# The list of whole expert tiles moved from VectorE to GpSimd in a one-core attention and mixture-of-experts kernel

**Trace summary.** The page is one execution under the profiler, slowest core; times in us unless marked ns, Lnnn a source line. Parts: engine busy times, 40 slices in busy tenths (PEclk is TensorE's granted clock), DMA queues, the critical chain, the costliest instruction groups (busy, mean ns, idle before and its releaser), DMA issues.

```text
span 482.5 us, 21953 instructions
## 1 busy us (share of the span) xinstructions
PE 441.0 (91%) x7770; PEld 328.5 (68%) x7771; DVE 408.6 (85%) x1426; ACT 284.1 (59%) x823; POOL 336.3 (70%) x460
## 2 busy tenths in 40 slices
PE   3899999999999999999999999778999999999980
PEld 2456656565656566566666565458999999999980
DVE  5499999999999999999999999785778877777771
ACT  3567666765676666667666666426555565556640
POOL 2444577678877877887877788455778877676773
PEclk9999999999999999999999999799999999999996
DMA  6734233533343334334434433257889998888810
GB/s 201 191 65 103 66 85 76 122 74 91 79 108 90 85 91 108 87 83 97 100 85 90 108 78 74 49 136 239 248 219 262 260 265 238 233 239 239 232 40 0
DMA packets 85470, 64.36 MB, mean 133 GB/s; under 512 B 41506, under 2 KB 73060, under 8 KB 85376
## 3 DMA queue, kind: packets, MB, share of 16 engines
q1 hardware_dynamic: 68736, 28.45, 25.3%
q10 hardware_dynamic: 12288, 26.05, 19.8%
q0 software_dynamic: 4352, 8.60, 5.0%
HBM read 49.18 MB, written 14.34 MB: 132 GB/s over the span
## 4 chain that ended last, share of the span: by engine, by line
PE 61%; ACT 13%; DVE 9%; issue 6%; DMA 5%; ACTq 2%; SPq 1%; POOL 1%; POOLq 0%; DVEq 0%
PE T L485 13%; PE S L475 12%; ACT k_own L951 8%; PE T L400 8%; PE M L414 5%; PE S L390 5%; PE M L358 5%; ACT prob_t L942 3%; PE M L449 2%; PE M L448 2%; PE S L378 2%; PE M L445 2%; DVE neg_max L575 2%; PE M L422 2%; DMA k_rows<-v_own 2%
## 5 line engine op out<-in xcount | busy, mean ns | idle before, releaser
L976 ACT ACTIVATE hidT<-S,w_tile 128x128 f32<-128x128 f32 x284 | 81.2, 368 | 56.0 <-PE S L475 53.4
L951 ACT ACTIVATE k_own<-k_pad,cf_sb 128x256 f32<-128x256 f32 x256 | 108.7, 503 | 2.4 <-POOL k_pad L1061 2.4
L942 ACT ACTIVATE prob_t<-T 128x512 f32<-128x512 f32 x128 | 69.6, 595 | 51.9 <-PE T L400 51.8
L1121 POOL DMA_INDIRECT out<-done_rows,token_i x71 | 71.6, 1009 | 19.1 <-issue 15.6
L575 DVE TENSOR_REDUCE neg_max<-S 128x16 f32<-128x1024 f32 x64 | 77.6, 1212 | 3.0 <-PE S L390 3.0
L485 PE MATMUL T<-w_sb,hidT 128*128 x568 | 77.0, 278 | 2.2 <-ACT hidT L976 1.6
L1088 POOL DMA_INDIRECT routed_rows<-row,place_i x64 | 68.8, 1075 | 13.8 <-issue 11.3
L581 DVE TENSOR_TENSOR below_max<-S,neg_max 128x1024 f32<-128x1024 f32 x64 | 77.7, 1214 | 0.1
L475 PE MATMUL S<-rowsT,w_tile 128*128 128x128 f32 x568 | 75.8, 276 | 0.0
L1074 POOL TENSOR_TENSOR rstd<-veps,cf_sb 128x1 f32<-128x1 f32 x64 | 36.3, 568 | 55.3 <-DVE veps L615 55.0
L485 PEld LDWEIGHTS T<-w_sb,hidT 128*128 128x128 f32 x568 | 69.0, 192 | 4.1 <-issue 3.3
(11 more groups left out here) (120 smaller groups left out, 706.4 us busy)
## 6 DMA issues: line engine op xcount, KB each, us to landing
w_tile<-w_with_b ACTq DMA_DIRECT2D x71, 322.0 KB
v_own<-k_rows SPq DMA_DIRECT2D x128, 72.0 KB, 2.4
rows_in<-routed_rows SPq DMA_DIRECT2D x71, 66.0 KB
k_rows<-v_rows SPq DMA_DIRECT2D x32, 144.0 KB, 2.9
xT<-x_turned SPq DMA_DIRECT2D x32, 128.0 KB, 2.8
x_in<-in_x SPq DMA_DIRECT2D x32, 128.0 KB, 3.5
out<-done_rows,token_i POOLq DMA_INDIRECT x71, 4.1
routed_rows<-row,place_i POOLq DMA_INDIRECT x64, 2.9
```

Source lines behind the costliest of these rows:

```text
L942: act.activation(prob_t[:, u % 2, 4 * half:4 * half + 4].rearrange("p n q -> p (n q)"), T[:, half], ACT.Exp, scale=SCALE).then_inc(prob_re ...
L951: ins = act.activation(k_own[:, b % 2, h, SEG:], k_pad[:, b % 2, SEG:], ACT.Identity, scale=cfs("own8")[:, h:h + 1])
L976: ins = act.activation(hidT[:, j % 2, c * P:(c + 1) * P], S[:, j % 2, c * P:(c + 1) * P], ACT.Gelu, bias=w1_tile[:, j % W1_RING, FF + c:FF ...
L1121: nc.gpsimd.indirect_dma_start(out=out_rows, out_offset=bass.IndirectOffsetOnAxis(ap=token_i[:, j:j + 1], axis=0), in_=done_rows[:, j], in ...
```

**Timings so far.**

- median of 3 runs: 483.89 us (483.22 to 485.6)
- the profiled execution, its own time and its span: 484.77 us, 482.5 us
- busy, share of the span: PE 91%, DVE 85%, POOL 70%, ACT 59%
- the ten microseconds before 300 us: DVE 9.69, PE 9.46, POOL 8.01, ACT 6.28 busy
- GpSimd, a 128x1 operation of L1077; the 128x1 power of L1074: 0.19 us; 0.57 us
- DMA from issue to landing, medians: v_own<-k_rows 2.4 us, k_rows<-v_rows 2.9 us

**Reference program.**

```python
x = layernorm(x + attention(x, Wq, Wkv, Wo, bo, Wo0, bo0))
expert_id = argmax(x @ wr + br)                      # one of 8 for each of 8192 rows
h = gelu(x @ w1[expert_id] + b1[expert_id])          # 128 -> 512
y = h @ w2[expert_id] + b2[expert_id]                # 512 -> 128
out = layernorm(x + y)
```

**Modification.** The chain of 13 VectorE operations on one partition goes. GpSimd makes the same list with one tile per partition (the counts by rounding in place of comparisons, the sums by halving), in two parts, at the heads of its units 57 and 59. SyncE stores the 40 x 3 numbers to DRAM and loads them back onto one partition, behind the loading of the values of batch 30. ScalarE issues the weights of tiles 0 to 3 behind the exponentials of units 62 and 63, where they stood ahead of them.

```diff
-        tile_e_i, tile_w1_i, tile_row_i = (sb(n, [1, TILES], I32) for n in ("tile_e_i", "tile_w1_i", "tile_row_i"))
+        tile_i = sb("tile_i", [1, TILES, 3], I32)
+        tile_e_i, tile_w1_i, tile_row_i = (tile_i[:, :, i] for i in range(3))
...
                 if b == BATCHES - 1:
-                    sp.wait_ge(full_ready, 1)
+                    sp.wait_ge(full_ready, 16)
...
                 place_v(b)
+                if b == BATCHES - 2:
+                    sp.wait_ge(full_set, 1)
+                    sp.dma_start(whole_rows, whole_i[0:FULL_TILES, :]).then_inc(full_out, 16)
+                    sp.wait_ge(full_out, 16)
+                    sp.dma_start(tile_i[:, 0:FULL_TILES], whole_rows.unsqueeze(0)).then_inc(full_ready, 16)
...
-                if k == 4 * FULL_GROUPS + 7:
-                    full_tiles()                      # VectorE, unit 59
...
+                exponentials(k, 0)
+                exponentials(k, 1)
                 if k == UNITS - 2:
-                    act.wait_ge(full_ready, 1)
+                    act.wait_ge(full_ready, 16)
                 if k >= UNITS - 2:
                     for t in range(2):
                         load_w1(2 * (k - UNITS + 2) + t, 2 * (k - UNITS + 2) + t)
-                exponentials(k, 0)
-                exponentials(k, 1)
...
+            def whole_tiles():
+                fill = base[:, (FULL_GROUPS - 1) % 2]
+                counts, cum = whole[:, 0, 4:12], whole[:, 3, 4:12]
+                pool.wait_ge(base_ready, FULL_GROUPS)
+                nc.gpsimd.tensor_scalar(filled[:, :], fill, 1.0 / P, -(P - 1) / (2.0 * P), ALU.mult, ALU.add).then_inc(full_step, 1)
...
+                nc.gpsimd.tensor_tensor(rounded[:, :], filled[:, :], cfs("whole_at"), ALU.add).then_inc(full_step, 1)
...
+                nc.gpsimd.tensor_scalar(whole_past[:, 0], cum, cfs("part"), 1.0, ALU.is_le, ALU.mult).then_inc(full_step, 1)
...
+                nc.gpsimd.tensor_tensor(whole_past[:, 1], whole_past[:, 0], whole_jump[:, :], ALU.mult).then_inc(full_step, 1)
...
+            def whole_columns():
+                pool.wait_ge(full_step, 9)
+                nc.gpsimd.tensor_tensor(past4[:, :, :], whole_past[:, :, 0:4], whole_past[:, :, 4:8], ALU.add).then_inc(full_step, 1)
...
+                nc.gpsimd.tensor_scalar(whole_i[:, 2:3], past1[:, 1], cfs("part_rows"), float(EXPERTS * REGION), ALU.add, ALU.min).then_inc(full_set, 1)
...
+                if k == 4 * FULL_GROUPS + 5:
+                    whole_tiles()                     # GpSimd, unit 57, 9 operations
+                elif k == 4 * FULL_GROUPS + 7:
+                    whole_columns()                   # GpSimd, unit 59, 6 operations
                 if k >= 1:
                     normalise(k - 1)
```

More of the change, by code:

```diff
@@ L37 @@
 PAD_TILE = 24
+ROUND = float(3 << 22)
 W1_RING = 8
@@ L65 @@
 NF = _layout(CF, [("cos", SEQ), ("sin", SEQ), ("ident", P), ("centre", P), ("own8", HALF), ("tok", ROWS),
-                  ("rev", 8), ("first", 8), ("part", 1), ("half", 1), ("upto", 64), ("before", 64), ("tile", TILES)])
+                  ("rev", 8), ("first", 8), ("part", 1), ("part_rows", 1), ("whole_at", 8), ("half", 1), ("upto", 64), ("before", 64), ("tile", TILES)])
 NB = _layout(CB, [("ident", P), ("mask", 2 * WIN), ("below", P), ("ones", P)])
@@ L94, in constants @@
     put(f, CF, "part", p[:, None])
+    put(f, CF, "part_rows", float(P) * p[:, None])
+    put(f, CF, "whole_at", ROUND - REGION // P * np.arange(8)[None])
     put(f, CF, "half", -0.5)
@@ L123, in layer @@
         routed = nc.dram_tensor("routed_rows", [EXPERTS * REGION + P, ROW], F32).ap()
+        whole_rows = nc.dram_tensor("whole_rows", [FULL_TILES, 3], I32).ap()
         k_rows = nc.dram_tensor("k_rows", [2, SEG + SEQ, 2 * SIDE], F32).ap()
@@ L177, in layer @@
         over, tiles8 = sb("over", [1, 8, 64]), sb("tiles8", [1, 8])
-        full8, cum_full8, taken8, rest8 = sb("full8", [1, 8]), sb("cum_full8", [1, 8]), sb("taken8", [1, 9]), sb("rest8", [1, 8])
+        taken8, rest8 = sb("taken8", [1, 9]), sb("rest8", [1, 8])
+        filled, rounded, whole = sb("filled", [P, 8]), sb("rounded", [P, 8]), sb("whole", [P, 4, 12])
+        whole_jump, whole_past = sb("whole_jump", [P, 8]), sb("whole_past", [P, 2, 8])
+        past4, past2, past1 = sb("past4", [P, 2, 4]), sb("past2", [P, 2, 2]), sb("past1", [P, 2, 1])
+        whole_i = sb("whole_i", [P, 3], I32)
+        full8, cum_full8 = whole[0:1, 0, 4:12], whole[0:1, 3, 4:12]
         cum_prod, cum8, jump8 = sb("cum_prod", [1, 8, 8]), sb("cum8", [1, 8]), sb("jump8", [1, 8])
@@ L222, in layer @@
         row_out = [sem(f"row_out{i}") for i in range(ROWS)]
-        full_step, full_ready = sem("full_step"), sem("full_ready")
+        full_step, full_set, full_out, full_ready = sem("full_step"), sem("full_set"), sem("full_out"), sem("full_ready")
         table_step, table_ready, pad_at_ready, pads_out = sem("table_step"), sem("table_ready"), sem("pad_at_ready"), sem("pads_out")
@@ L529, in _ @@
                     scores(k + 2)
-            pe.wait_ge(full_ready, 1)
+            pe.wait_ge(full_ready, 16)
             pe.wait_ge(w2_in, 16)
@@ L656, in add_places @@
                     dve.wait_ge(base_ready, g)
+                if g == FULL_GROUPS + 1:
+                    dve.wait_ge(full_step, 1)
                 ranks = M1[:, RANK_AT:RANK_AT + 40]
@@ L695, in row_column @@
                 return dve.tensor_scalar(tile_row_i[:, lo:hi], tile_row[:, lo:hi], float(EXPERTS * REGION), None, ALU.min)
[L697 to L723, removed]
             def tail(t):
@@ L760, in tail @@
                     dve.wait_ge(table_step, 4)
+                    dve.wait_ge(full_ready, 16)
                     dve.tensor_reduce(tiles8[:, :], over[:, :, :], AX.X, ALU.add).then_inc(table_step, 1)
-                    dve.tensor_tensor(taken8[:, 0:8], full8[:, :], cum_full8[:, :], ALU.subtract).then_inc(table_step, 1)
+                    dve.tensor_tensor(taken8[:, 0:8], full8, cum_full8, ALU.subtract).then_inc(table_step, 1)
                 elif t == 15:
@@ L768, in tail @@
                     dve.wait_ge(table_step, 8)
-                    dve.tensor_tensor(taken8[:, 0:8], taken8[:, 0:8], full8[:, :], ALU.min).then_inc(table_step, 1)
+                    dve.tensor_tensor(taken8[:, 0:8], taken8[:, 0:8], full8, ALU.min).then_inc(table_step, 1)
                 elif t == 17:
@@ L1050, in _ @@
             nc.gpsimd.memset(row[:, :, :], 0.0).then_inc(setup_pool, 1)
+            nc.gpsimd.memset(whole[:, :, 0:4], 0.0)
             nc.gpsimd.memset(pad[:, :], 0.0).then_inc(pad_step, 1)
@@ L1089, in send @@
                                              in_=row[:, u % ROWS], in_offset=None).then_inc(row_out[u % ROWS], 16)
+            def whole_tiles():
[3 more added lines that the diff above has]
+                nc.gpsimd.tensor_scalar(filled[:, :], fill, 1.0 / P, -(P - 1) / (2.0 * P), ALU.mult, ALU.add).then_inc(full_step, 1)
+                pool.wait_ge(full_step, 1)
+                nc.gpsimd.tensor_tensor(rounded[:, :], filled[:, :], cfs("whole_at"), ALU.add).then_inc(full_step, 1)
+                pool.wait_ge(full_step, 2)
+                nc.gpsimd.tensor_scalar(counts, rounded[:, :], 1.0, -ROUND, ALU.mult, ALU.add).then_inc(full_step, 1)
+                pool.wait_ge(full_step, 3)
+                nc.gpsimd.tensor_tensor(whole[:, 1, 4:12], counts, whole[:, 0, 3:11], ALU.add).then_inc(full_step, 1)
+                nc.gpsimd.tensor_scalar(whole_jump[:, :], counts, -float(P), float(REGION), ALU.mult, ALU.add).then_inc(full_step, 1)
+                pool.wait_ge(full_step, 5)
+                nc.gpsimd.tensor_tensor(whole[:, 2, 4:12], whole[:, 1, 4:12], whole[:, 1, 2:10], ALU.add).then_inc(full_step, 1)
+                pool.wait_ge(full_step, 6)
+                nc.gpsimd.tensor_tensor(cum, whole[:, 2, 4:12], whole[:, 2, 0:8], ALU.add).then_inc(full_step, 1)
+                pool.wait_ge(full_step, 7)
+                nc.gpsimd.tensor_scalar(whole_past[:, 0], cum, cfs("part"), 1.0, ALU.is_le, ALU.mult).then_inc(full_step, 1)
+                pool.wait_ge(full_step, 8)
+                nc.gpsimd.tensor_tensor(whole_past[:, 1], whole_past[:, 0], whole_jump[:, :], ALU.mult).then_inc(full_step, 1)
@@ new lines, in whole_columns @@
+            def whole_columns():
+                pool.wait_ge(full_step, 9)
+                nc.gpsimd.tensor_tensor(past4[:, :, :], whole_past[:, :, 0:4], whole_past[:, :, 4:8], ALU.add).then_inc(full_step, 1)
+                pool.wait_ge(full_step, 10)
+                nc.gpsimd.tensor_tensor(past2[:, :, :], past4[:, :, 0:2], past4[:, :, 2:4], ALU.add).then_inc(full_step, 1)
+                pool.wait_ge(full_step, 11)
+                nc.gpsimd.tensor_tensor(past1[:, :, :], past2[:, :, 0:1], past2[:, :, 1:2], ALU.add).then_inc(full_step, 1)
+                pool.wait_ge(full_step, 12)
+                nc.gpsimd.tensor_scalar(whole_i[:, 0:1], past1[:, 0], 1.0, float(EXPERTS - 1), ALU.mult, ALU.min)
```

(2 more changed lines are left out.)

**Outcome.** About level: a run takes 0.41% less time than it did.

| | before | after |
|---|---|---|
| median | 484.41 us (20 runs, 483.22 to 487.45) | 482.74 us (20 runs, 479.99 to 484.53) |
| ratio to before | | 0.9959, 95% interval 0.9943 to 0.9976 |
| the profiled execution, its own time and its span | 484.77 us, 482.5 us | 483.46 us, 481.4 us |
| busy: PE, DVE, POOL, ACT | 91%, 85%, 70%, 59% | 92%, 84%, 70%, 59% |

The account below looks back on a forecast made before the run. The prediction took VectorE to set the pace in the attention units and TensorE to bound the expert tiles. It summed 5.3 - 0.5 + 0.2 = 5.0 us of gain, for 478.9 us, range 477.0 to 481.4.

Parts of the forecast that it names:

- VectorE's chain was the price of unit 59, and its removal is worth 5.3 us there: Attention units 59 and 60: without VectorE's tile-list chain both take about 4.5 us, gaining 3.7 + 1.6 = 5.3 us.
- A small GpSimd operation costs 0.3 us a step: GpSimd's 15 small operations: about 0.3 us each with its wait, 2.6 us in unit 57 and 1.8 us in unit 59.
- The trip of the list through DRAM: Behind GpSimd's operations: a new round trip of some 4.5 us; SyncE waits for it before storing the last batch's values.
- GpSimd's lateness costs 0.5 us, through the last values of v_own: Unit 62: GpSimd falls about 3 us behind, the last v_own may land up to 1 us late; 0.5 us taken off.
- strongest way to no gain: Small operations take 0.57 us, the list comes over 4 us later, v_own holds unit 62, the clock falls: about 483.5 us.
- GpSimd does not hold VectorE: Attention units: the forecast's sum had no term for GpSimd's operations holding VectorE's steps.
- Once VectorE's chain is gone, the clock costs nothing more: After the chain's removal: the sum had no further clock cost; expert tiles, bound by TensorE, simply start earlier.
- The weights behind the exponentials gain 0.2 us net: Unit 62: about 1 us returns, but the next two issues stand before the table load and first Gelu; net 0.2 us.

**Why the gain came out at 1.7 us where 5 were forecast.**

The main cause: the 15 operations were put into GpSimd's queue ahead of work that others wait for. They take 4.1 us of GpSimd's time, and its lateness took back about 3 of the 5.6 us that VectorE gained in units 59 and 60 (a unit is 128 rows of the attention, its length the distance of two large subtractions on VectorE). With the same operations behind GpSimd's last additions, on a list made from 12 groups that needs only rows sent long before, the kernel took 480.17 us, a ratio of 0.9894 to the kernel before, where the change has 482.74 us and 0.9959; its trace needs 31.78 us from unit 58 to the first second product of the expert tiles, that of the change 34.80 us and that of the kernel before 35.60 us. The 12 groups alone, with the operations ahead of the additions, did not do it: 481.85 us, 0.9940.

- **VectorE's chain was the price of unit 59, and its removal is worth 5.3 us there: right.** Units 59 and 60 together became 5.62 us shorter (8.22 to 4.36 us and 6.08 to 4.32 us), and the clock is at 1.00 in that stretch.
- **A small GpSimd operation costs 0.3 us a step: right.** The nine of unit 57 took 2.46 us (292.63 to 295.09) and the six of unit 59 1.68 us (303.26 to 304.94); 2.6 and 1.8 us were forecast. The trip of the list through DRAM delayed nothing in the change: SyncE stood 1.2 us for its first half, but what it issues next, the storing of the last values, had to wait 0.9 us longer for ScalarE's copy of them, and the list was there before the wait for GpSimd's rows.
- **GpSimd's lateness costs 0.5 us, through the last values of v_own: this step failed.** It cost 3.0 us: against the trace with the operations behind GpSimd's additions, that of the change is longer by 0.96 us in unit 58, by 1.63 us in units 61 and 62, and by 0.44 us from unit 63's start to the first second product. The forecast put the list into SyncE's queue and left out the other thing that SyncE waits for ahead of the first rows: the rows that GpSimd sends for unit 51. These stand behind the 15 operations; the send began at 306.84 us and had landed 4.27 us later. The first rows and, queued behind them, the last values came late, TensorE stood 0.69 and 1.49 us in unit 62, and its clock fell to 0.50. With the two turned round on SyncE the rows stood behind the values: TensorE waited 1.73 us for them, and the kernel took 482.52 us. With the list made from 12 groups, four units earlier, neither wait is there. The forecast's strongest way to no gain had this very end, the last values holding unit 62 and the clock falling there, but made it hang on operations of 0.57 us; they took 0.28 us a step, and it came all the same, through the rows.
- **GpSimd does not hold VectorE: the sum had no term for it.** Pushed back, GpSimd's addition for k met VectorE's scoring steps in unit 58. One of them took 0.80 in place of 0.19 us and the unit 5.69 in place of 4.74 us. With the list made four units earlier, and nothing else changed, the same happened in units 54 and 58 (5.70 and 5.75 us); with the operations behind the additions unit 58 took 4.73 us again. The Trainium skill, "SBUF — State Buffer", section "SBUF: two separate sides", has GpSimd and VectorE share a pair of ports as an exclusive lock when VectorE's operation has two SBUF inputs and GpSimd's reads SBUF. The trace agrees for the addition: the held step has two inputs in SBUF and ends at 298.99 us, 0.10 us behind the end of the addition that began first; the next step, a reduction with one input, ran beside GpSimd's addition for q and took 0.19 us, against 0.18 us before.
- **Once VectorE's chain is gone, the clock costs nothing more: the sum took this for granted, and it failed as well.** It fell in unit 63 in the change, behind the two waits of TensorE. It fell there even where no wait for rows or values was left, though for a shorter time: with the operations behind the additions it was at 0.51 and 0.64 from 318 to 322 us, in the change at 0.50 to 0.70 until 326 us. Where it held in unit 63, it had fallen earlier: in units 59 and 60 of the kernel before, and in unit 59 with the list made four units earlier alone. With the weights behind the exponentials, the stretch from unit 63's start to the first second product was 8.01 us at the full clock and 9.47 us in the change, so the fallen clock took about 1.5 us back. About 1.0 us of that stays where no such wait is left (9.03 us). Why it falls in unit 63 with no such wait stays open. TensorE had been busy for 0.63 of the 2 us ahead of that fall; but in the kernel before it was busy for 0.82 us from 320 to 322 us, and the clock stayed at 1.00.
- **The weights behind the exponentials gain 0.2 us net: wrong in size, and by the traces in sign.** The traces with the weights behind and a wait-free unit 62 have 4.76 and 4.80 us for it, against 5.39 us before: 0.6 us gained, where the forecast had about 1 us. But with the next two issues between the last exponentials and the table load, the first second product comes 1.34 us later at the full clock, where the forecast had 0.8 us. With the operations behind GpSimd's additions, the two runs that differ in this order alone took 480.17 us with the weights behind and 479.49 us with them ahead; that is within the noise, and by the fifth expert tile their traces are 0.46 us apart, the same way.

The sum of the change in its trace: 5.62 us gained in units 59 and 60; 0.95 us lost in unit 58, 1.07 us in units 61 and 62, and 2.80 us on the way into the tiles, of which 1.34 us is the weights' place and the rest, about 1.5 us, the clock. What is left, 0.80 us, is below the 1.7 us of the medians; a single execution of this kernel lies within 479.99 and 484.53 us.

**What to carry to other kernels.**

Before work is moved to an engine with idle time, list what stands behind it in that engine's queue and who waits for that, each semaphore of each waiting queue; the moved work is best put behind the last thing that another engine still needs. Ask also which of the neighbour's operations it will now run beside. GpSimd was busy for 8.01 of 10 us, so it had about 1 us of slack per unit; 2.46 us put into one unit made it late for those behind it.

**What the runs showed of the hardware.**

- In the change a GpSimd operation on 128x8 numbers took 0.20 us (0.32 us for the one that takes a number per partition), and one that waits for the one before it started 0.28 us after that one's start.
- Beside GpSimd's indirect DMA the traces do not agree. In the change `at_top`, a two-input step of VectorE, took 0.39 us and ended 0.05 us behind the end of the DMA's issue (1.09 us long, from 297.02 us). In the kernel before a two-input step of the same size took 0.18 us at 296.64 us, wholly inside such an issue (295.86 to 296.95 us). So the issue as a whole does not hold VectorE; whether its last part does was not tried.
- A GpSimd operation with one tensor input did not hold VectorE: a 128x32 addition that began at 296.12 us of the change, inside the 0.81 us of GpSimd's scaling of rows, took 0.20 us, against 0.18 us before. There the Trainium skill, "SBUF — State Buffer", section "SBUF: two separate sides", whose lock counts any GpSimd operation that reads SBUF, is wider than the trace.
- The indirect send of unit 51's rows took 4.27 us from its start to landing in the change, where the median of such sends is 2.8 us; with the operations behind the additions it took 2.7 us.
